# Two small loads move to SyncE's queue, and the keyless-batch test moves into VectorE's preparation

## The diff under test

The loads of the first keys' rows (8 KB) and of the mask (0.9 KB) leave ScalarE's queue, where they stood ahead of `flat_c` (78 KB), and are issued by SyncE behind the first features and weights. VectorE's part of `flag` leaves the step list and runs in the preparation, ahead of the padding and of the query biases. TensorE's part stays a step, and in `MIX` both steps of stream `L` now come after `q0` and `k0` instead of around `k0`. TensorE's `flag` waits for 12 preparation steps instead of 14.

```diff
@@ order of the steps
-MIX = ("ALALNNCANDEECDCN
+MIX = ("AALLNNCANDEECDCN
...
@@ semaphores
         PREP_DVE, PREP_LATE = 14, 2
+        PREP_SET = PREP_DVE - 2
@@ SyncE
             for part in range(2):
                 load_x(0, part)
                 sp.dma_start(w_qk0[:, part, :, :].rearrange("p c u -> p (c u)"), w_d["qk0"][:, part * C * U:(part + 1) * C * U]).then_inc((q0_loaded, k0_loaded)[part], 16)
+            sp.dma_start(first_keys, c_first_d).then_inc(first_loaded, 16)
+            sp.dma_start(mask_u8[:, :], mask_d).then_inc(mask_loaded, 16)
             sp.wait_ge(xq_loaded[0], 16)
             load_keys(0)
@@ TensorE
             def flag():
-                pe.wait_ge(prep_dve, PREP_DVE)
+                pe.wait_ge(prep_dve, PREP_SET)
                 pe.wait_ge(flag_steps, 2)
@@ ScalarE
-            act.dma_start(first_keys, c_first_d).then_inc(first_loaded, 16)
-            act.dma_start(mask_u8[:, :], mask_d).then_inc(mask_loaded, 16)
             act.dma_start(flat_c[:, :], flat_d).then_inc(flat_loaded, 16)
@@ VectorE
+            dve.wait_ge(first_loaded, 16)
+            nc.vector.reduce_sum(first_sum[:, :], first_keys, AX.X).then_inc(flag_steps, 1)
+            dve.wait_ge(flag_steps, 1)
+            nc.vector.tensor_scalar(first_masked[:, :], first_sum[:, :], 0.0, None, ALU.is_equal).then_inc(flag_steps, 1)
             dve.wait_ge(mask_loaded, 16)
             nc.vector.tensor_scalar(pad1_all[:, :], mask_u8[:, :], BIG, None, ALU.mult).then_inc(pads_made, 1)
             dve.wait_ge(prep_act, 2)
@@ VectorE, steps
-            def flag():
-                dve.wait_ge(first_loaded, 16)
-                nc.vector.reduce_sum(first_sum[:, :], first_keys, AX.X).then_inc(flag_steps, 1)
-                dve.wait_ge(flag_steps, 1)
-                nc.vector.tensor_scalar(first_masked[:, :], first_sum[:, :], 0.0, None, ALU.is_equal).then_inc(flag_steps, 1)
```

More of the change, by code:

```diff
@@ L117 @@
            "R": [("rows",)], "L": [("flag",), ("general",)]}
-MIX = ("ALALNNCANDEECDCNPICWNCWDPJEWJICPDDICPJDNDIPIAJPIAAAJCJIHHJDERPCDECEDCJDCDPAIAAKAHIJNAAAPBPBEJABPJIFFIBJICPBFEFPBEBPBBBFN"
+MIX = ("AALLNNCANDEECDCNPICWNCWDPJEWJICPDDICPJDNDIPIAJPIAAAJCJIHHJDERPCDECEDCJDCDPAIAAKAHIJNAAAPBPBEJABPJIFFIBJICPBFEFPBEBPBBBFN"
        "DENPFBFPBEFPFEBEDCPBFBFDNKFPCDFBFBCBDCHPBDEBCKBBDCFAPBAFBFPAFDACPNBCFDCPDCPJDCBIDBBNAFAFFFJIFAAJAEIFBJFPBKFBFBIFJIPHHBPJ"
@@ L1220, in _ @@
             dve.wait_ge(prep_dve, PREP_DVE)
-            run({"rows": rows_summed, "flag": flag, "general": general, "f": add_hidden, "split": weights_lo, "keys": keys, "masks": masks, "late": late_masks, "v0": values0, "S": self_maxima, "M": self_spread, "O": self_out, "dev": deviation0, "norm": norm1,
+            run({"rows": rows_summed, "general": general, "f": add_hidden, "split": weights_lo, "keys": keys, "masks": masks, "late": late_masks, "v0": values0, "S": self_maxima, "M": self_spread, "O": self_out, "dev": deviation0, "norm": norm1,
                  "v1": values1, "proj": residual1, "norm2": norm2,
```

## What the kernel has to compute

```python
# layer 0: queries = x, keys = values = ctx
Q, K, V = relu(queries @ Wq.T + bq), relu(keys @ Wk.T + bk), relu(values @ Wv.T + bv)
scores = einsum('bqd,bkd->bqk', Q_, K_) / sqrt(16)       # heads split
key_mask = sign(abs(sum(keys, axis=-1)))                 # a row of keys that sums to 0 is masked
scores = where(key_mask == 0, NEG, scores); scores = where(tril == 0, NEG, scores)
out = softmax(scores) * query_mask @ V_                  # heads merged
x = layer_norm(out + queries)
# layer 1
x1 = x + causal_self_attention(ln1(x), tgt_padding_mask) @ sa_wproj + sa_bproj
x2 = x1 + cross_attention(ln2(x1), ln2(ctx)) @ ed_wproj + ed_bproj
result = x2 + relu(ln3(x) @ ff_w1 + ff_b1) @ ff_w2 + ff_b2
```

## Baseline

| | before |
|---|---|
| median of 3 executions | 367.95 us (367.56 to 372.68) |
| the profiled execution | 367.8 us |
| its span | 366.1 us |
| TensorE matmul busy | 348.3 us (95%) |
| VectorE busy | 224.6 us (61%) |
| ScalarE busy | 170.9 us (47%) |
| GpSimd busy | 52.2 us (14%) |
| mean granted TensorE clock | 0.999 of full speed |
| chain that ended last, by engine | PE 76%, DVE 13%, DMA 5%, ACT 2% |
| loads of the first 16 us | 3.37 MB, mean 211 GB/s |

### One profiled run, no edit

One profiled execution on the slowest core, in us unless ns is written; L12 is line 12 of the kernel. 1 busy time (PEld: TensorE's weight loads), 2 busy tenths in 40 slices (PEclk: granted clock), 3 DMA queues, 4 the chain that ended last, 5 costly groups with the idle time before them and its releaser, 6 DMA issues.

```text
span 366.1 us, 9692 instructions
## 1 busy us (share of the span) xinstructions
PE 348.3 (95%) x4144; PEld 262.9 (72%) x4144; DVE 224.6 (61%) x563; ACT 170.9 (47%) x299; POOL 52.2 (14%) x67
## 2 busy tenths in 40 slices
PE   8988999999999999999999999999999999999996
PEld 4656788777965678876876776766987768675674
DVE  4789998436668746567945758556944464264412
ACT  2267652650664255673444062763453643614350
POOL 2023331041022010122100041130100031000000
PEclk9999999999999999999999999999999999999999
DMA  7759202000000002000000200000000000000000
GB/s 200 218 192 376 69 23 92 2 2 0 27 0 2 2 7 81 27 14 15 3 2 8 79 2 14 2 2 14 1 4 0 2 2 2 15 2 13 4 2 25
DMA packets 5300, 14.12 MB, mean 39 GB/s; under 512 B 689, under 2 KB 2982, under 8 KB 5002
## 3 DMA queue, kind: packets, MB, share of 16 engines
q1 hardware_dynamic: 4970, 13.42, 11.1%
q10 hardware_dynamic: 288, 0.09, 0.1%
HBM read 12.59 MB, written 0.92 MB: 37 GB/s over the span
## 4 chain that ended last, share of the span: by engine, by line
PE 76%; DVE 13%; DMA 5%; ACT 2%; issue 2%; SPq 1%; POOL 0%; DVEq 0%
PE ring L501 35%; PE ring L743 8%; PE acc L647 8%; PE ring L757 5%; PE ring L622 5%; DVE negmax L1031 4%; PE ring L602 4%; PE ring L596 3%; DMA xh<-in_keys 3%; PE ring L634 2%; DVE negmax L1010 2%; PE ring L666 2%; PE ring L614 2%; DMA w_qk<-in_w_qk 1%; PE ring L708 1%
## 5 line engine op out<-in xcount | busy, mean ns | idle before, releaser
L1031 DVE TENSOR_REDUCE negmax<-ring 112x2 f32<-112x750 f32 x64 | 57.0, 936 | 23.7 <-PE ring L743 23.0
L856 ACT ACTIVATE exps<-ring 125x896 f32<-125x896 f32 x48 | 41.4, 914 | 39.5 <-PE ring L757 39.2
L1248 POOL TENSOR_SCALAR_AFFINE_SELECT exps<-exps 112x896 f32<-112x896 f32 x32 | 30.8, 987 | 118.9 <-ACT exps L856 118.9
L1010 DVE TENSOR_REDUCE negmax<-ring 112x8 f32<-112x896 f32 x32 | 33.4, 1085 | 22.1 <-PE ring L602 22.0
L743 PE MATMUL ring<-k,q 32*112 32x376 f32 x256 | 38.5, 518 | 1.2 <-ACT exps L856 0.5
L647 PE MATMUL acc<-exps,v 125*17 125x112 f32 (+1 forms) x1280 | 38.9, 261 | 0.2
L647 PEld LDWEIGHTS acc<-exps,v 125*17 125x17 f32 (+1 forms) x1280 | 28.1, 97 | 12.9 <-issue 10.3
L856 ACT ACTIVATE exps<-ring,pad 112x896 f32<-112x896 f32 x32 | 30.5, 1004 | 10.7 <-PE ring L634 10.6
L501 PE MATMUL ring<-w_b,h 128*112 128x256 f32 x128 | 29.3, 382 | 0.0
L501 PEld LDWEIGHTS ring<-w_b,h 128*112 128x112 f32 x128 | 22.1, 177 | 5.8 <-issue 1.1
L501 PE MATMUL ring<-n,w_b 128*128 128x224 f32 x128 | 25.7, 357 | 0.2
(11 more groups left out here) (139 smaller groups left out, 547.2 us busy)
## 6 DMA issues: line engine op xcount, KB each, us to landing
c_nat<-in_ctx SPq DMA_DIRECT2D x4, 750.0 KB
w_b<-in_w_b SPq DMA_DIRECT2D x1, 2304.0 KB, 13.4
xk_t<-in_xk_t SPq DMA_DIRECT2D x8, 224.0 KB, 4.6
w_a<-in_w_a SPq DMA_DIRECT2D x1, 1280.0 KB, 6.0
xh<-in_keys SPq DMA_DIRECT2D x4, 224.0 KB, 4.1
x_nat<-in_x SPq DMA_DIRECT2D x4, 224.0 KB, 3.3
out<-x SPq DMA_DIRECT2D x8, 112.0 KB, 1.8
rows_sb<-in_row SPq DMA_DIRECT2D x1, 560.0 KB, 7.8
```

The source lines that it names most:

```text
L856: return nc.scalar.activation(exps[0:k, EXP_AT[job], :, :], o[0:k, :, 0:4 * T], ACT.Exp, bias=bias)
L1010: v_max[b].step(nc.vector.tensor_reduce(negmax[0][:, slot(g, b), 2 * m_:2 * m_ + 2, :], o[0:T, :, 0:4 * T].rearrange("p r (j t) -> p r j t ...
L1031: x_max[b].step(nc.vector.tensor_reduce(negmax[1][:, b, 2 * m_:2 * m_ + 2, i], o[0:T, :, 0:S], AX.X, ALU.max, negate=True), g, 2 * i + m_ + 1)
L1248: p_masked[b].step(nc.gpsimd.affine_select(e, e, [[0, 8], [1, T]], ALU.is_ge, 0.0, base=0, channel_multiplier=-1), g, k)
```

## Timing with the edit

Slower: a run takes 0.56% more time than it did.

| | before | after |
|---|---|---|
| median of 6 executions | 367.75 us | 370.22 us (369.82 to 370.83) |
| the profiled execution, its span | 367.8 us, 366.1 us | 369.82 us, 368.1 us |
| mean granted TensorE clock over the span | 0.999 | 0.994 |
| TensorE matmul busy | 348.3 us | 348.5 us |

The ratio of the times is 1.0056 with a 95% interval of 1.0029 to 1.0084: the kernel is slower, by 2.1 us by this ratio and by 2.5 us by the two medians, and the time lies above the predicted range. All six executions after show a mean granted clock of 0.993 to 0.995.

The account below looks back on a forecast made before the run. The prediction took a chain of loads, ending with the second group's keys at 21.95 us, to bound the first 12 us that the change touches. It summed 367.95 + 0.6 to about 368.5 us, range 367.1 to 369.8.

Parts of the forecast that it names:

- the sum: Whole kernel: 367.95 us before plus 0.6 us of delay left from the later first sum of keys, about 368.5 us.
- `k0` starts 0.57 us sooner, but the flag's product and with it the first sum of keys come 1.4 us later: First 12 us: `k0` starts at about 7.9 us, flag's product at about 9.75, VectorE's first sum of keys at about 11.05.
- Less the 0.81 us of slack, 0.6 us stays: VectorE's 0.81 us wait for the second group's keys absorbs part of the 1.4 us delay; 0.6 us is paid.
- The moved loads land at about 7.9 us, and the query biases end near 9.0: Start: moved loads queue behind the first weights; query biases, before at 7.59 us, hold ScalarE's first work by about 1.1.
- The keys of the second group land within 0.1 us of before: Load chain setting the early end: same bytes stand ahead, so the landing at 21.95 us moves by 0.1 or less.
- The rival for the other side: Later waits for loads or buffers absorb the delay, earlier `k0` brings 0.57 us: about 367.4 us; no separate chance given.

## Looking back

### Why the prediction missed the time

The forecast was 368.5 us, with a range up to 369.8; the kernel takes 370.22. The direction was right. The step that failed is the sum: its one term, 0.6 us for a later first sum of keys, stands for the smaller part of the cause, and it has none for TensorE's clock, which it put at nothing without giving a reason.

**The main cause.** The change puts both steps of the keyless-batch test behind `k0`. TensorE then runs `q0` and `k0` without a break and has nothing left until VectorE has the key masks: it sits idle for 2.44 us at one stretch, where it had sat idle 0.65 us there before. Behind that stretch its granted clock is at 0.50 (1.2 GHz) instead of 1.00 (2.4 GHz) for about 3.4 us, and 32 score products take 1.85 us instead of 1.05. With the new order put alone into the old kernel, the time was 370.50 us; with six useless products added in the idle stretch, the clock stayed up in all ten executions and the time was 368.77 us. So the clock is worth 1.7 us there, which is also what 3.4 us at half speed would lose. The same products in the whole change brought it from 370.22 to 368.75 us: of the 2.4 us over the 367.84 of the kernel before, 1.5 went with the clock and 0.9 stayed. Within the new order alone the clock shows too: eight executions at a mean clock of 0.994 or 0.995 took 370.02 to 370.72 us, two at 0.991 took 371.80 and 371.87.

The Trainium skill, page "TensorE: Matmul & The Clock Gate", section "What's actually happening", says that the activity monitor sets the clock "based on how busy the PE has been recently", and knows a half-rate and a full state. The trace agrees: 0.50 and 1.00 are the two levels seen, and the fall follows the stretch in which TensorE was busy 1.44 us of 4.

**`k0` starts 0.57 us sooner, but the flag's product and with it the first sum of keys come 1.4 us later.** The order of events was right, the size too large: that sum came at 9.98 us in the trace after and at 10.81 with the order alone, against 9.65 before, so 0.3 to 1.2 us later. What the step did not ask is what TensorE does meanwhile. An earlier `k0` and later masks are the two ends of one idle stretch; the forecast named both, and read no danger in the gap between them.

**"Less the 0.81 us of slack, 0.6 us stays."** The term was near in size, 0.6 against the 0.7 to 0.9 us that stayed with the clock held up, but by luck: its delay was too large, and its path was wrong. The 0.81 us was VectorE's wait for the second group's keys. With the new order alone and the idle stretch filled, the first sum of keys came 0.95 us later; by the forecast's own rule 0.14 us of that would have stayed, and on VectorE itself even less did: its small instruction `c_var`, 4 us behind the wait, started at 26.40 us against 26.38. But the first group's softmax had no such wait. Its exponentials on ScalarE came 0.91 us later, and GpSimd's masking of them ended at 27.28 instead of 26.36. `c_var`, which starts while that masking runs, took 0.91 us instead of 0.17 and ended with it, and VectorE's next maxima came 0.75 us late; that execution took 368.56 us against 367.8, 0.76 more. Slack in front of one instruction belongs to the paths through it, not to all of them.

In the whole change without filling both parts add up in the trace: the later masks and the half clock bring VectorE 0.95 us late to the second group's keys (22.92 against 21.97), `c_var` again takes 0.90 us, and the maxima come 1.68 us late (28.14 against 26.46).

**The moved loads land at about 7.9 us, and the query biases end near 9.0.** Wrong in that trace, though it cost nothing. The first weights landed at 6.30 us in the trace after (SyncE's next issue follows them) instead of 7.70, the first keys' rows were used at 6.53, and the biases were ready at 7.45, sooner than the 7.59 of before. The landing varies, though: in an execution of the whole change with the idle stretch partly filled, with the same loads in the same order, the weights landed at 7.40, the first keys' rows were used at 7.62 and the biases were ready at 8.54. The forecast took the landing of the weights to be fixed by bytes.

**The keys of the second group land within 0.1 us of before.** Not so either. In the trace after they were issued at 12.58 us and landed 7.8 us later, at 20.4 against 21.95, and VectorE, late by then, no longer waited for them. With the moved loads and the old order VectorE had them 0.54 us sooner (21.43 against 21.97). It changed nothing measurable; that kernel took 367.80 us against 367.84. That also shows that the moved loads have no part in the loss.

**The rival for the other side**, 367.4 us if the delay were absorbed, missed likewise: here the earlier `k0` brought nothing, as TensorE's next work behind it waited for VectorE's key masks (2.44 us).

### What to carry to other kernels

Before bringing a product forward, ask what TensorE has to do behind it: where the step after it waits for another engine, the product is better left as filling, since here the idle time that was merged into one stretch brought the granted clock down. Read the clock by windows as well as the busy share, which counts a product at half clock as busy. And subtract slack only after following every path that the delayed work feeds, through GpSimd as well: here the delay reached VectorE as one short instruction that took over five times as long (0.91 against 0.17 us).

### What the runs showed of the hardware

**The clock fell behind an idle stretch of 2.4 us.** In two traces, one of the whole change and one of the new order alone, an idle stretch of 2.44 and of 2.36 us, 9 us into the run and behind work at full clock, was followed by half clock, for 3.4 and for about 6.8 us. All sixteen executions of these two kernels had a mean clock of 0.991 to 0.995, against 0.998 or more in 41 of 44 of the kernel before. With four products in the stretch, the mean clock was still 0.993 to 0.994 in four executions of ten; with six, it was 0.998 or more in all ten of the order alone, and low in one of ten of the whole change (0.989, 372.04 us). Partly filled idle time thus gave a time that differed from execution to execution. The kernel before is not free of it: three of the 44 executions had a mean clock of 0.989, 0.991 and 0.995 and took 371.29, 372.31 and 370.06 us. Where in the run it fell in those was not seen.

**A short VectorE instruction under GpSimd's masking ended only with it.** `c_var` adds a constant to 125x6 values, once for each of the four groups. In the seven traces of this study it ran 28 times. Twelve times it started while GpSimd's `affine_select` on the exponentials was running; it then took 0.68 to 0.92 us and ended 0.02 to 0.04 us after it. The other sixteen times it took 0.17 us. Not every VectorE instruction is held so: the one ahead of it, `c_mv`, took 0.51 us under the masking and clear of it alike.

**The first weights landed sooner where the two small loads had moved.** The mask is 112 rows of 8 bytes. These are the transfer rates in 0.25 us slices from the start to 10 us, of the kernel before and then of the kernel after:

```profile
GB/s 0 0 0 0 0 0 0 119 172 265 311 354 353 335 135 181 174 187 234 300 271 293 280 340 353 378 318 265 242 236 221 155 179 217 180 201 197 310 342 326
```

```profile
GB/s 0 0 0 0 0 0 0 74 147 155 336 393 373 382 355 336 330 312 373 387 346 362 335 228 168 158 150 224 208 164 139 250 262 135 98 143 256 320 308 368
```

From 3.5 to 4.75 us the rate was 135 to 234 GB/s before and 312 to 373 after; a dip now comes at about 5.75 us, before the mask lands at 6.7 us (3.6 us after its issue at 3.11). In the five other traces of this study SyncE's issue behind the first weights, which waits for them, came at 7.57 and 7.78 us with the two loads where they had been, and at 6.30, 6.72 and 7.40 with them moved. What in these loads does it is not shown. In the first dip ScalarE's queue moved 135 packets and 0.04 MB, more than the mask and the first keys' rows have together, so part of it is `flat_c`, which the change also brings forward; none of the three was tried alone. The Trainium skill, page "DMA: Bandwidth & Descriptors", section "Why small descriptors are slow (HBM only)", names a fixed overhead for each packet; no run here shows whether that is what slowed the weights.
